# A two-layer expert kernel: the second layer's results added to the output by accumulating scatters, each waiting for the landing of the one before

## The chip, the cores and the metric

One core of a Trainium2 chip. The metric is the time in microseconds that the device needs for one execution of the program; the median of several runs is compared. The profile is one further execution, recorded by the hardware profiler.

## What is computed

The input is 16 images of 128 channels and 16x16 pixels, that is 4096 tokens of 128 features. Six blocks follow each other, each added to its input: an adaptive convolution, a box convolution, softmax attention, a first mixture of experts, linear attention, and a second mixture of experts. The change touches the last three. The reference for the second mixture, with the layer norm ahead of it and the addition behind it:

```python
B, S, D, F, E, K = (4, 512, 128, 512, 8, 2)
gate_logits = jnp.einsum('bsd,de->bse', x, Wg)
topv, topi = jax.lax.top_k(gate_logits, K)
w = jax.nn.softmax(topv, axis=-1)
gw = jnp.sum(w[..., None] * jax.nn.one_hot(topi, E, dtype=x.dtype), axis=-2)
y = jnp.zeros_like(x)
for e in range(n_experts):
    h = jax.nn.silu(jnp.einsum('bsd,df->bsf', x, W[e])) * jnp.einsum('bsd,df->bsf', x, V[e])
    y = y + gw[..., e:e + 1] * jnp.einsum('bsf,fd->bsd', h, W2[e])
...
t = t + _L3_ffn_ref(_ln_t(t), L3_ffn_Wg, L3_ffn_W, L3_ffn_V, L3_ffn_W2)
```

So every token goes to two of eight experts, and the two results are added with weights w1 = 1/(1+r) and w2 = r/(1+r), where r is the exponential of the difference of its two logits. The first mixture is the same with F = 256.

## The kernel before, in words

All tokens lie in SBUF as T, 32 tiles of 128 tokens by 128 features. Names of tensors begin with d_ for the first mixture, e_ for linear attention and f_ for the second mixture.

**First experts** (`experts` with `split` given, L2134). The routing has sorted the tokens into 71 tiles of 128 slots, each tile of one expert. Per tile TensorE transposes the normed rows, multiplies them with the gate and up weights in three passes (x high by w high, x high by w low, x low by w high, L2278 or L2281), transposes the hidden values (L2290) and multiplies with the down weights (L2299). ScalarE does the Silu and the copies out of PSUM, VectorE (DVE) the norm, the low part of x, the hidden product (L2389) and the copy of the result (L2395). GpSimd scatters each result tile to memory (L2228). SyncE loads the rows (L2187) in a ring of 12 buffers. Beside this the weights of the second mixture are split into high and low parts (`WeightSplit`, 16 pieces of 128x512): SyncE loads a raw piece (L1339), ScalarE rounds it to the high part (L1343), DVE subtracts (L1352). Piece n is handled in the round of tile n, so in the first 16 of the 71 tiles.

**Linear attention** (`linear_attention`, L1356) runs over 16 items of two tiles in a pipeline whose order on each engine is written out as a list of (lag, function). On DVE the list begins with `shifts`; `combine_first`, which adds the first mixture's results to T (L1589), stands fifth, ahead of `moments`. SyncE stores the finished tokens as rows for the second mixture (L1429), 16 stores, in a memory tensor of 130 columns: 128 features, mean and reciprocal deviation.

**Routing of the second mixture** (`route`, L1882): DVE finds the two best experts, counts, and builds for each of 71 tiles the list of tokens to gather and the list of places to scatter to. SyncE stores mean and deviation to the rows (L1954) and then loads the down weights (L1955). GpSimd issues the first two gathers (L1300). At the end DVE works out the two weights per token (L2118 to L2120).

**Second experts** (`experts` with `out` given) are like the first, with rows gathered by GpSimd (L1300, a ring of 4) and results scattered by GpSimd into a memory tensor `f_results` with two places per token (ring of 8). GpSimd's order is written out: gather n+4 ahead of scatter n-3. A gather waits for the norm of tile n+1, a scatter for the result of its tile; `result` on DVE waits for the landing of the scatter eight tiles back. When all scatters have landed, the results are loaded back in eight parts (L2212), the second ones scaled on ScalarE (L2368), added to T by products with the identity on TensorE (L2326, L2330), the first ones scaled and added on DVE (L2421), and the sums are stored to the output (L2216).

```python
for n in range(TILES_IN):
    if n + AHEAD < TILES_IN:
        gather(n + AHEAD)
    if n >= 3:
        scatter(n - 3)
```

Of the kernel before, what the change touches and what calls it, by code (L numbers as in the profile page):

```python
# [29 lines left out]
P = 128  # L30
# [1250 lines left out]
class Moe:  # L1281
# [5 lines left out]
    def __init__(self, nc, k, hidden, tag, streamed):  # L1287
        self.F = hidden
        self.tag = tag
        self.streamed = streamed  # L1290
        self.w_high, self.w_low = (k.sb(f"{tag}_{s}", [P, self.E, 2 * hidden], F32R) for s in ("w_high", "w_low"))
        if streamed is None:
            self.rows_dram = nc.dram_tensor(f"{tag}_token_rows", [TOK, C + 2], F32, kind="Internal").ap()
            self.weight = k.sb(f"{tag}_weight", [P, Moe.TOP, TILES])
        else:
            self.weight, self.scattered, self.cleared = streamed.weight, streamed.scattered, streamed.cleared
        self.y_dram = nc.dram_tensor(f"{tag}_results", [TOK * self.TOP, C], F32, kind="Internal").ap()
# [6 lines left out]
    def allocate_lists(self, k):  # L1304
# [3 lines left out]
        if self.streamed is None:  # L1308
            self.gather = k.sb(f"{tag}_gather", [P, self.SLOT_TILES], U32)
            self.scatter = k.sb(f"{tag}_scatter", [P, self.SLOT_TILES], U32)  # L1310
            self.xg = k.sb(f"{tag}_xg", [P, 4, C + 2])
# [7 lines left out]
class WeightSplit:  # L1319
# [15 lines left out]

    def load(self, sp, i):
# [19 lines left out]
def linear_attention(nc, top, wq_dram, wkv_dram, first, second):  # L1356
# [9 lines left out]
    with ExitStack() as ctx:  # L1366
# [47 lines left out]
        def _(sp):  # L1414
# [22 lines left out]
            sp.wait_ge(rows_stored, 16 * N)  # L1437
# [134 lines left out]
        def _(dve):  # L1572
# [77 lines left out]
            pipeline(dve, [(-2, shifts), (0, features), (1, sums), (2, normalise), (-4, combine_first), (-4, moments),  # L1650
# [220 lines left out]
def route(nc, top, moe, w_out_dram):  # L1871
# [17 lines left out]
    with ExitStack() as ctx:  # L1889
# [4 lines left out]
        stats = sb("row_stats", [P, TILES, 2])  # L1894
        moment = sb("moment", [P, 2, TILES])
        variance = sb("variance", [P, TILES])
# [39 lines left out]
        descending_ready, gather_ready = sem("descending_rd", "gather_rd")  # L1936
        gap_ready, ratio_ready, both_ready, count_ps, row_ready, table_ps = sem(
# [12 lines left out]
        @block.sync  # L1950
        def _(sp):
            rows = moe.rows_dram.rearrange("(p t) c -> p t c", p=P)
            sp.wait_ge(rstd_ready, 1)
            sp.dma_start(rows[:, :, C:C + 2], stats[:]).then_inc(stats_stored, 16)  # L1954
            sp.dma_start(moe.w_out[:], w_out_dram).then_inc(moe.weights_in, 16)  # L1955

        @block.gpsimd
        def _(pool):
# [24 lines left out]
            nc.gpsimd.iota(number[0:P // 2], pattern=[[1, TILES]], base=-MIDDLE, channel_multiplier=TILES, **whole)  # L1983
            nc.gpsimd.iota(number[P // 2:P], pattern=[[1, TILES]], base=1, channel_multiplier=TILES,
# [3 lines left out]
                           **whole).then_inc(up_to_ready, 1)  # L1988
            pool.wait_ge(stats_stored, 16)
# [5 lines left out]
        def _(act):  # L1995
# [5 lines left out]
            nc.scalar.activation(ratio[:], rank[:], ACT.Exp).then_inc(ratio_ready, 1)  # L2001
            act.wait_ge(consts_ready, 2)
# [34 lines left out]
        def _(dve):  # L2037
# [77 lines left out]
            step(nc.vector.scalar_tensor_tensor(target[:], target[:], 2.0, empty[:], ALU.mult, ALU.add))  # L2115
            nc.vector.scalar_tensor_tensor(moe.scatter[:], FOUND[:, 1, 0:SLOT_TILES], 0.0, target[:], ALU.not_equal, ALU.add)
            dve.wait_ge(ratio_ready, 1)
            step(nc.vector.tensor_scalar(moe.weight[:, 0], ratio[:], 1.0, None, ALU.add))  # L2118
            step(nc.vector.reciprocal(moe.weight[:, 0], moe.weight[:, 0]))
            nc.vector.tensor_tensor(moe.weight[:, 1], ratio[:], moe.weight[:, 0], ALU.mult)  # L2120


def experts(nc, top, moe, split=None, out=None, stale=None):
# [14 lines left out]
    with ExitStack() as ctx:  # L2138
# [4 lines left out]
        xn = sb("x_normed", [P, 4, C])  # L2143
        xT = sb("x_high", [P, 2, P], F32R)
# [5 lines left out]
        PARTS = 8  # L2150
        STEP = TILES // PARTS
        if out is not None:
            T = top.T
            ys = sb("ys", [P, TILES, moe.TOP, C])
            ys_in = sem(*(f"ys_in{i}" for i in range(PARTS)))
            scaled, summed, added, out_stored = sem("scaled", "summed", "added", "out_stored")
            SUM = lambda i: ps[:, (0, 1, 2, 3, 6, 4, 5, 7)[i], :]
        gathered = sem(*(f"gathered{b}" for b in range(XRING))) if streamed else moe.gathered
        stored = sem(*(f"stored{b}" for b in range(RING)))
        x_normed, xT_ps, x_high_ready, x_ready, gu_ps, silu_ready, h_ready, h_ps, hT_ready, y_ps, y_ready = sem(  # L2160
# [13 lines left out]
        if streamed:  # L2174
            @block.sync
            def _(sp):
# [28 lines left out]
        if out is not None:  # L2205
            @block.sync
            def _(sp):
                for b in range(RING):
                    sp.wait_ge(stored[b], 16 * ((TILES_IN - b + RING - 1) // RING))
                parts = moe.y_dram.rearrange("(p i t c) d -> i p t c d", t=STEP, p=P, c=moe.TOP)  # L2210
                for i in range(PARTS):
                    sp.dma_start(ys[:, i * STEP:(i + 1) * STEP], parts[i]).then_inc(ys_in[i], 16)  # L2212
                out_parts = out.rearrange("(i t p) c -> i p t c", t=STEP, p=P)
                for i in range(PARTS):
                    sp.wait_ge(added, i + 1)
                    sp.dma_start(out_parts[i], T[:, i * STEP:(i + 1) * STEP, :]).then_inc(out_stored, 16)  # L2216
                sp.wait_ge(out_stored, 16 * PARTS)

        @block.gpsimd
        def _(pool):  # L2220
# [4 lines left out]
            def scatter(n):  # L2225
                pool.wait_ge(y_ready, n + 1)
                at = xg[:, n % RING, C:C + 1].bitcast(U32) if streamed else moe.scatter[:, n:n + 1]
                nc.gpsimd.indirect_dma_start(  # L2228
                    moe.y_dram, bass.IndirectOffsetOnAxis(ap=at, axis=0),
                    y[:, n % RING, :], None, bounds_check=TOK * moe.TOP - 1,  # L2230
                    oob_is_err=False).then_inc(stored[n % RING], 16)
# [17 lines left out]
        def _(pe):  # L2249
# [69 lines left out]
            if out is not None:  # L2319
                pe.wait_ge(h_ready, TILES_IN)  # L2320
                pe.wait_ge(x_ready, TILES_IN)
                pe.wait_ge(hT_ready, TILES_IN)
                for i in range(PARTS):
                    if i == PARTS - 1:
                        pe.wait_ge(y_ready, TILES_IN)
                    nc.tensor.matmul(SUM(i), ident[:], T[:, i * STEP:(i + 1) * STEP, :].rearrange("p t c -> p (t c)"),  # L2326
                                     start=True, stop=False)
                for i in range(PARTS):
                    pe.wait_ge(scaled, i + 1)
                    nc.tensor.matmul(SUM(i), ident[:], ys[:, i * STEP:(i + 1) * STEP, 1, :],  # L2330
                                     start=False, stop=True).then_inc(summed, 1)

        @block.scalar
        def _(act):
# [20 lines left out]
            for n in range(TILES_IN + 1):  # L2355
# [6 lines left out]
                if split is not None and n < split.pieces:  # L2362
                    split.high_on_scalar(act, n)
            if out is not None:
                for i in range(PARTS):
                    act.wait_ge(ys_in[i], 16)
                    for t in range(i * STEP, (i + 1) * STEP):
                        ins = nc.scalar.activation(ys[:, t, 1], ys[:, t, 1], ACT.Copy, scale=moe.weight[:, 1, t:t + 1])  # L2368
                    ins.then_inc(scaled, 1)

        @block.vector
        def _(dve):
            def normed_x(n):
                dve.wait_ge(gathered[n % XRING], 16 * (n // XRING + 1))
                if n >= 4:
                    dve.wait_ge(xT_ps, n - 3)
                nc.vector.tensor_scalar(xn[:, n % 4, :], xg[:, n % XRING, 0:C], xg[:, n % XRING, STATS:STATS + 1],
# [13 lines left out]
            def result(n):  # L2391
# [3 lines left out]
                nc.vector.tensor_copy(y[:, n % RING, :], Y(n)).then_inc(y_ready, 1)  # L2395
# [6 lines left out]
            for n in range(TILES_IN + 2):  # L2402
# [10 lines left out]
                if split is not None and n < split.pieces:  # L2413
                    split.low(dve, nc.vector, n)
            if out is not None:
                for i in range(PARTS):
                    dve.wait_ge(ys_in[i], 16)
                    dve.wait_ge(summed, i + 1)
                    for j in range(STEP):
                        t = i * STEP + j  # L2420
                        ins = nc.vector.scalar_tensor_tensor(T[:, t, :], ys[:, t, 0], moe.weight[:, 0, t:t + 1],  # L2421
                                                             SUM(i)[:, j * C:(j + 1) * C], ALU.mult, ALU.add)
                    ins.then_inc(added, 1)
# [101 lines left out]
def program(nc, d, out):  # L2525

    Kit.used.clear()
    with ExitStack() as ctx:
# [20 lines left out]
        linear_attention(nc, top, d["lin_wq"], d["lin_wkv"], first, second)  # L2549
# [19 lines left out]
```

## Time and profile before

| | us |
|---|---|
| median of 3 runs | 795.34 (793.83 to 799.81) |
| profiled execution | 794.18 |
| its span, first to last instruction | 792.4 |
| PE (TensorE matmul) busy | 695.4 (88%) |
| DVE (VectorE) busy | 542.4 (68%) |
| ACT (ScalarE) busy | 417.0 (53%) |
| POOL (GpSimd) busy | 397.1 (50%) |
| mean granted TensorE clock | 0.966 of full speed |

Busy times leave out register, semaphore and DMA-issuing instructions. A chain of waits is followed back from the last instruction to whatever released it; "issue" in it is time for which the profile shows no cause. The time of a DMA there and in the lists of transfers runs from the start of the instruction that issues it to its landing. In a timeline the brackets say how long the engine was idle ahead of the instruction and what ended that. Stages, by the names that begin: first experts from about 324 to 449 us, linear attention from 451 to 535, routing from 535 to 563, second experts from 563 to 773, the end to 792.

### The profile page before, as it was taken

What the parts mean: (1) busy time and instruction counts of PE and PEld (TensorE: products, weight loads), DVE (VectorE), ACT (ScalarE), POOL (GpSimd) and SP (SyncE); (2) the same over time, 40 slices, a digit from 0 to 9 for tenths busy, and PEclk for the clock granted to TensorE, in tenths of its full rate; (3) what the DMA queues carried; (4) which work ended last, traced back from release to release, by engine and by line L of the source; (5) the groups of instructions that cost most, each with busy time, mean ns of one, the idle gap of its engine ahead of it and who ended that gap; (6) DMA issues with size and microseconds to landing.
All of it is one profiled execution on the core that took longest, in us unless ns stands there. A gap on an engine that the chain in (4) does not pass through costs nothing. (4 is left out here: it accounts for less than half of the span.)

```text
span 792.4 us, 17718 instructions
## 1 busy us (share of the span) xinstructions
PE 695.4 (88%) x5041; PEld 523.8 (66%) x5041; DVE 542.4 (68%) x1778; ACT 417.0 (53%) x1114; POOL 397.1 (50%) x457
## 2 busy tenths in 40 slices
PE   3797988988888988689999767789899999999996
PEld 1454765666666654467888546675688888888872
DVE  7654875899999986477777379978544544445434
ACT  2241436788888862366555377752244444444435
POOL 4600424478888875146666500003377677766740
PEclk9899899999999999899999899998899999999998
DMA  6200000011111122364333233115111111111209
GB/s 217 63 2 11 18 1 1 14 42 56 46 52 49 49 67 79 111 183 117 86 92 86 69 101 90 41 54 109 28 41 46 46 48 46 48 48 45 52 20 318
DMA packets 52745, 53.29 MB, mean 67 GB/s; under 512 B 13475, under 2 KB 41515, under 8 KB 52400
## 3 DMA queue, kind: packets, MB, share of 16 engines
q1 hardware_dynamic: 43216, 34.45, 15.2%
q0 software_dynamic: 8864, 17.46, 7.6%
q8 instruction: 47, 0.77, 0.4%
q14 instruction: 42, 0.34, 0.1%
q10 hardware_dynamic: 576, 0.27, 0.1%
HBM read 30.40 MB, written 18.47 MB: 62 GB/s over the span
## 5 line engine op out<-in xcount | busy, mean ns | idle before, releaser
L2389 DVE TENSOR_TENSOR f_h<-ps,f_silu 128x512 f32<-128x512 f32 x71 | 49.0, 691 | 95.9 <-ACT f_silu L2339 95.9
L2228 POOL DMA_INDIRECT d_results<-d_y,d_xg x71 | 70.9, 999 | 58.2 <-DVE d_y L2395 31.1
L2339 ACT ACTIVATE f_silu<-ps 128x512 f32<-128x512 f32 x71 | 42.4, 597 | 109.6 <-PE ps L2278 109.5
L2228 POOL DMA_INDIRECT f_results<-f_y,f_scatter x71 | 71.8, 1011 | 47.1 <-issue 33.0
L1300 POOL DMA_INDIRECT f_xg<-f_token_rows,f_gather x71 | 69.0, 972 | 41.9 <-issue 19.5
L1174 DVE TENSOR_REDUCE negmax<-ps 128x2 f32<-128x512 f32 x128 | 82.3, 686 | 9.7 <-PE ps L988 8.2
L881 ACT ACTIVATE X<-ps 128x512 f32<-128x512 f32 x128 | 69.7, 601 | 26.7 <-PE ps L1007 26.6
L1828 POOL DMA_INDIRECT d_rows<-d_row_buffers,d_slot x64 | 63.6, 994 | 25.6 <-issue 14.6
L2299 PE MATMUL ps<-f_w_out,f_hT 128*128 x568 | 75.3, 275 | 0.6 <-DVE f_y L2395 0.6
L2299 PEld LDWEIGHTS ps<-f_w_out,f_hT 128*128 128x128 f32 x568 | 69.1, 192 | 0.8 <-issue 0.8
L2278 PE MATMUL ps<-f_w_high,f_x_high 128*128 x142 | 50.4, 437 | 0.0
L1005 PE MATMUL ps<-qa,ka 32*128 32x256 f32 x256 | 40.0, 330 | 7.3 <-DVE qb L1180 4.5
L2339 ACT ACTIVATE d_silu<-ps 128x256 f32<-128x256 f32 x71 | 27.0, 380 | 36.7 <-PE ps L2281 36.7
L2299 PE MATMUL ps<-d_w_out,d_hT 128*128 x284 | 45.5, 283 | 0.0
L2278 PE MATMUL ps<-f_w_low,f_x_high 128*128 x142 | 45.2, 400 | 0.0
L2389 DVE TENSOR_TENSOR d_h<-ps,d_silu 128x256 f32<-128x256 f32 x71 | 29.9, 422 | 21.8 <-ACT d_silu L2339 21.8
L2278 PE MATMUL ps<-f_w_high,f_x_low 128*128 x142 | 44.4, 394 | 0.0
L2351 ACT ACTIVATE f_hT<-ps 128x512 f32<-128x512 f32 x71 | 42.9, 604 | 1.1 <-PE ps L2290 1.1
L2290 PE MATMUL ps<-ident,f_h 128*128 128x128 f32 x284 | 42.6, 273 | 0.1
L1961 POOL IOTA f_descending<- 128x8 f32 x1 | 0.1, 143 | 82.9 <-POOLq L1366 82.9
L1005 PEld LDWEIGHTS ps<-qa,ka 32*128 32x128 f32 x256 | 24.4, 184 | 24.4 <-DVE qb L1180 9.1
L357 PE MATMUL ps<-fmap,wdiag 128*64 128x256 f32 x288 | 35.9, 406 | 4.8 <-DVE wdiag L478 4.8
(367 smaller groups left out, 1933.9 us busy)
## 6 DMA issues: line engine op xcount, KB each, us to landing
d_xg<-d_rows SPq DMA_DIRECT2D x71, 66.0 KB, 1.9
d_row_buffers<-T SPq DMA_DIRECT2D x32, 128.0 KB, 2.4
f_raw<-in_f_in SPq DMA_DIRECT2D x16, 256.0 KB, 2.8
e_yg<-d_results SPq DMA_DIRECT2D x16, 256.0 KB, 2.6
f_ys<-f_results SPq DMA_DIRECT2D x8, 512.0 KB, 6.5
X<-in_x SPq DMA_DIRECT2D x4, 512.0 KB, 5.4
d_raw<-in_d_in SPq DMA_DIRECT2D x8, 256.0 KB, 2.7
f_token_rows<-T SPq DMA_DIRECT2D x16, 128.0 KB, 2.2
```

What stands on the lines that cost most here:

```text
L881: nc.scalar.activation(prob[:, h].rearrange("p t q -> p (t q)"), ps[:, h % 2, :], ACT.Exp, scale=SCALE).then_inc(prob_ready, 1)
L1005: nc.tensor.matmul(o, ka[rows, b, g, keys], qa[rows, b, g, :], start=True, stop=False)
L1174: nc.vector.tensor_reduce(negmax[:, :, h // HG, col:col + 1], ps[:, 2 + h % 2, :].rearrange("p (t k) -> p t k", t=2), AX_X, ALU.max, negat ...
L1300: nc.gpsimd.indirect_dma_start(self.xg[:, n % 4, :], None, self.rows_dram, bass.IndirectOffsetOnAxis(ap=self.gather[:, n:n + 1], axis=0)). ...
L1828: nc.gpsimd.indirect_dma_start(self.rows_dram, bass.IndirectOffsetOnAxis(ap=self.slot[:, b, c, t:t + 1], axis=0), self.rows[:, b, t, c, :] ...
L2228: nc.gpsimd.indirect_dma_start(moe.y_dram, bass.IndirectOffsetOnAxis(ap=at, axis=0), y[:, n % RING, :], None, bounds_check=TOK * moe.TOP - ...
L2278: ins = nc.tensor.matmul(o, x[:, n % 2, :], of_expert(w, n)[:, cols], start=(i == 0), stop=(i == len(passes) - 1))
L2290: ins = nc.tensor.transpose(HT(n)[:, c * P:(c + 1) * P], h[:, n % 2, c * P:(c + 1) * P], ident[:])
L2299: ins = nc.tensor.matmul(Y(n), hT[:, n % 2, c * P:(c + 1) * P], moe.w_out[:, bass.ds(e, 1), c, :].rearrange("p e c -> p (e c)"), start=(c ...
L2339: nc.scalar.activation(silu[:, n % 2, :], GATE(n), ACT.Silu).then_inc(silu_ready, 1)
L2351: nc.scalar.activation(hT[:, n % 2, :], HT(n), ACT.Copy).then_inc(hT_ready, 1)
L2389: nc.vector.tensor_tensor(h[:, n % 2, :], UP(n), silu[:, n % 2, :], ALU.mult).then_inc(h_ready, 1)
```

## The change

Results of the second mixture are no longer stored apart and summed at the end. The output is first filled with T: each store of rows in linear attention gets a second one to `out`. Each result tile is scaled by its slots' weights as it leaves PSUM, and GpSimd scatters it into `out` with an accumulating DMA. Before it issues scatter n, GpSimd waits for the landing of scatter n-1. The load, scaling, sums and stores at the end are gone.

For this the weights travel with the rows: the rows get 132 columns, with w1 and w2 - w1 behind the statistics; a slot's weight is w1 + second_choice * (w2 - w1), worked out on DVE per tile from the gathered row. The routing works out w1 on ScalarE as exp(-ln(1 + r)) and the difference on GpSimd, ahead of the gathers instead of at the end on DVE, and the store of the row values waits for them and stands behind the load of the down weights. Rows are numbered by tile and partition in the place of partition and tile.

Two more edits: the weight pieces are handled at tiles 3, 7, 11, ... 63 in the place of 0 to 15, and `combine_first` stands first in DVE's list in the place of fifth.

```diff
-            token_rows = second.rows_dram.rearrange("(p n t) c -> n p t c", p=P, t=2)
+            token_rows = second.rows_dram.rearrange("(n t p) c -> n p t c", p=P, t=2)
+            out_rows = out.rearrange("(n t p) c -> n p t c", p=P, t=2)
...
-                sp.dma_start(token_rows[n, :, :, 0:C], T[:, 2 * n:2 * n + 2, :]).then_inc(rows_stored, 16)
+                for rows in (token_rows[n, :, :, 0:C], out_rows[n]):
+                    sp.dma_start(rows, T[:, 2 * n:2 * n + 2, :]).then_inc(rows_stored, 16)
...
-            pipeline(dve, [(-2, shifts), (0, features), (1, sums), (2, normalise), (-4, combine_first), (-4, moments),
+            pipeline(dve, [(-4, combine_first), (-2, shifts), (0, features), (1, sums), (2, normalise), (-4, moments),
...
+    def piece_at(self, tile):
+        i, rest = divmod(tile - 3, 4)
+        return i if rest == 0 and 0 <= i < self.pieces else None
...
-            rows = moe.rows_dram.rearrange("(p t) c -> p t c", p=P)
-            sp.wait_ge(rstd_ready, 1)
-            sp.dma_start(rows[:, :, C:C + 2], stats[:]).then_inc(stats_stored, 16)
             sp.dma_start(moe.w_out[:], w_out_dram).then_inc(moe.weights_in, 16)
+            rows = moe.rows_dram.rearrange("(t p) c -> p t c", p=P)
+            sp.wait_ge(weight_ready, 2)
+            sp.dma_start(rows[:, :, C:C + 4], stats[:]).then_inc(stats_stored, 16)
...
+            pool.wait_ge(ratio_ready, 1)
+            pool.wait_ge(weight_ready, 1)
+            step(nc.gpsimd.tensor_tensor(weight_step, ratio[:], first_weight, ALU.mult))
+            nc.gpsimd.tensor_tensor(weight_step, weight_step, first_weight, ALU.subtract).then_inc(weight_ready, 1)
             pool.wait_ge(stats_stored, 16)
...
+            nc.scalar.activation(log_sum[:], ratio[:], ACT.Ln, bias=1.0).then_inc(log_sum_ready, 1)
+            act.wait_ge(log_sum_ready, 1)
+            nc.scalar.activation(stats[:, :, 2], log_sum[:], ACT.Exp, scale=-1.0).then_inc(weight_ready, 1)
...
-            step(nc.vector.scalar_tensor_tensor(target[:], target[:], 2.0, empty[:], ALU.mult, ALU.add))
-            nc.vector.scalar_tensor_tensor(moe.scatter[:], FOUND[:, 1, 0:SLOT_TILES], 0.0, target[:], ALU.not_equal, ALU.add)
-            dve.wait_ge(ratio_ready, 1)
-            step(nc.vector.tensor_scalar(moe.weight[:, 0], ratio[:], 1.0, None, ALU.add))
-            step(nc.vector.reciprocal(moe.weight[:, 0], moe.weight[:, 0]))
-            nc.vector.tensor_tensor(moe.weight[:, 1], ratio[:], moe.weight[:, 0], ALU.mult)
+            nc.vector.tensor_tensor(moe.scatter[:], target[:], empty[:], ALU.add)
+            nc.vector.tensor_scalar(moe.second_choice[:], FOUND[:, 1, 0:SLOT_TILES], 0.0, None, ALU.not_equal)
...
-                    if n - LEAD + 2 < split.pieces:
-                        split.load(sp, n - LEAD + 2)
+                    i = split.piece_at(n - RING + 1)
+                    if i is not None and i + 2 < split.pieces:
+                        split.load(sp, i + 2)
...
             def scatter(n):
                 pool.wait_ge(y_ready, n + 1)
...
+                if n >= 1:
+                    pool.wait_ge(stored[(n - 1) % RING], 16 * ((n - 1) // RING + 1))
+                nc.gpsimd.indirect_dma_start(
+                    out, bass.IndirectOffsetOnAxis(ap=moe.scatter[:, n:n + 1], axis=0),
+                    y[:, n % RING, :], None, bounds_check=TOK - 1, oob_is_err=False,
+                    compute_op=ALU.add).then_inc(stored[n % RING], 16)
...
-                if split is not None and n < split.pieces:
-                    split.high_on_scalar(act, n)
+                if split is not None and split.piece_at(n) is not None:
+                    split.high_on_scalar(act, split.piece_at(n))
...
+                if not streamed:
+                    if n >= 6:
+                        dve.wait_ge(y_ready, n - 5)
+                    nc.vector.scalar_tensor_tensor(
+                        w[:, n % 6:n % 6 + 1], xg[:, n % XRING, C + 3:C + 4], moe.second_choice[:, n:n + 1],
+                        xg[:, n % XRING, C + 2:C + 3], ALU.mult, ALU.add).then_inc(weighted, 1)
...
+                dve.wait_ge(weighted, n + 1)
+                nc.vector.tensor_scalar(y[:, n % RING, :], Y(n), w[:, n % 6:n % 6 + 1], None, ALU.mult).then_inc(y_ready, 1)
```

Also gone are, in `experts`, the loads and stores of SyncE, the sums of TensorE and DVE and the scaling of ScalarE that stood behind the last tile.

## Rows read from the trace of the kernel before

**Rows 1.** Busy time by stretch: stretch, length, then busy us per engine, granted clock.

```profile
core 0: us, PE busy (x) PEld busy (x) DVE busy (x) ACT busy (x) POOL busy (x), PEclk, DMA share, GB/s
460.00:490.00 30.00, 19.98 (x117) 16.38 (x116) 26.48 (x116) 24.72 (x80) 0.00 (x0) 1.00 0.29 84
575.00:765.00 190.00, 190.00 (x1273) 169.07 (x1272) 93.41 (x264) 83.87 (x200) 129.05 (x131) 1.00 0.18 46
```

**Rows 2.** The chain of waits that ended last, near its end: start, length, what.

```profile
768.26 0.30 DVE f_y L2395
...
768.61 0.71 issue
769.32 0.98 POOL f_results L2228
...
771.05 2.12 DMA f_results<-f_y,f_scatter
...
773.33 3.61 DMA f_ys<-f_results
```

**Rows 3.** GpSimd's timeline in the second experts: start, length, instruction, idle before it.

```profile
577.49 1.02 POOL L2228 DMA_INDIRECT f_results<-f_y,f_scatter  x1 [0.52 <-issue]
578.82 0.97 POOL L1300 DMA_INDIRECT f_xg<-f_token_rows,f_gather  x1 [0.30 <-issue]
580.33 1.01 POOL L2228 DMA_INDIRECT f_results<-f_y,f_scatter  x1 [0.55 <-issue]
```

**Rows 4.** The scatters' own instructions (min/median/max ns, first and last start), and their landing.

```profile
L2228 POOL DMA_INDIRECT f_results<-f_y,f_scatter x71: 980/1012/1033, 574.7 to 771.1; - x71
...
DMA to landing us min/median/max: 2.1/2.3/3.7
```

**Rows 5.** DMA issues: tensors, queue, count, size, median us from issue to landing.

```profile
f_w_out<-in_f_out SPq DMA_DIRECT2D x1, 2048.0 KB, 13.7
...
f_xg<-f_token_rows,f_gather POOLq DMA_INDIRECT x71, 2.6
...
f_token_rows<-f_row_stats SPq DMA_DIRECT2D x1, 32.0 KB, 8.2
```

**Rows 6.** Timelines of ScalarE, GpSimd and DVE in the first experts, and one line's instructions.

```profile
330.85 0.63 ACT L1343 ACTIVATE f_w_high<-f_raw 128x512 fp32r<-128x512 f32 x1 [3.45 <-DMA f_raw<-in_f_in]
...
335.49 1.49 POOL L2228 DMA_INDIRECT d_results<-d_y,d_xg  x1 [15.48 <-DVE d_y L2395]
...
365.23 0.98 POOL L2228 DMA_INDIRECT d_results<-d_y,d_xg  x1 [0.91 <-DVE d_y L2395]
...
396.26 0.98 POOL L2228 DMA_INDIRECT d_results<-d_y,d_xg  x1 [0.54 <-issue]
397.74 0.98 POOL L2228 DMA_INDIRECT d_results<-d_y,d_xg  x1 [0.50 <-issue]
...
400.15 0.38 ACT L2339 ACTIVATE d_silu<-ps 128x256 f32<-128x256 f32 x1 [0.64 <-PE ps L2281]
400.56 0.42 DVE L2389 TENSOR_TENSOR d_h<-ps,d_silu 128x256 f32<-128x256 f32 x1 [0.33 <-ACT d_silu L2339]
...
L1352 DVE TENSOR_TENSOR f_w_low<-f_raw,f_w_high x16: 672/692/752, 331.5 to 362.8; 128x512 fp32r<-128x512 f32 x16
```

**Rows 7.** DVE's timeline in the first rounds of linear attention.

```profile
458.56 1.26 DVE L1589 SCALAR_TENSOR_TENSOR T<-e_yg,d_weight,T 128x128 f32<-128x128 f32 x4
...
463.24 0.42 DVE L1614 SCALAR_TENSOR_TENSOR e_q<-e_q_exp,e_q_pos 128x256 f32<-128x256 f32 x1 [0.55 <-ACT e_q_pos L1485]
```

**Rows 8.** The row stores' instructions, and timelines of GpSimd and ScalarE in the routing.

```profile
L1429 SPq DMA_DIRECT2D f_token_rows<-T x16: 359/360/376, 479.0 to 531.7; - x16
...
535.50 0.14 POOL L1961 IOTA f_descending<- 128x8 f32 x1 [82.89 <-POOLq L1366]
...
541.68 0.23 ACT L2001 ACTIVATE f_ratio<-f_rank 128x32 f32<-128x32 f32 x1 [2.48 <-DVE f_rank L2054]
...
560.60 1.06 POOL L1300 DMA_INDIRECT f_xg<-f_token_rows,f_gather  x1 [18.34 <-DVE f_gather L2110]
```

More of the change, by code:

```diff
@@ L1292, in __init__ @@
         if streamed is None:
-            self.rows_dram = nc.dram_tensor(f"{tag}_token_rows", [TOK, C + 2], F32, kind="Internal").ap()
-            self.weight = k.sb(f"{tag}_weight", [P, Moe.TOP, TILES])
+            self.rows_dram = nc.dram_tensor(f"{tag}_token_rows", [TOK, C + 4], F32, kind="Internal").ap()
         else:
             self.weight, self.scattered, self.cleared = streamed.weight, streamed.scattered, streamed.cleared
-        self.y_dram = nc.dram_tensor(f"{tag}_results", [TOK * self.TOP, C], F32, kind="Internal").ap()
+        if streamed is not None:
+            self.y_dram = nc.dram_tensor(f"{tag}_results", [TOK * self.TOP, C], F32, kind="Internal").ap()
     def gather_rows(self, nc, n):
@@ L1353, in low, with linear_attention @@
                              ALU.subtract).then_inc(self.low_ready, 1)
-def linear_attention(nc, top, wq_dram, wkv_dram, first, second):
+def linear_attention(nc, top, wq_dram, wkv_dram, first, second, out):
     T, ps, ident = top.T, top.ps, top.ident
@@ L1436, in _ @@
                 store(n)
-            sp.wait_ge(rows_stored, 16 * N)
+            sp.wait_ge(rows_stored, 32 * N)
         @block.gpsimd
@@ L1893, in route @@
         logits = top.logits
-        stats = sb("row_stats", [P, TILES, 2])
+        stats = sb("row_stats", [P, TILES, 4])
         moment = sb("moment", [P, 2, TILES])
+        log_sum = sb("log_sum", [P, TILES])
         variance = sb("variance", [P, TILES])
@@ L1982, in _ @@
             pool.wait_ge(up_to_ready, 1)
-            nc.gpsimd.iota(number[0:P // 2], pattern=[[1, TILES]], base=-MIDDLE, channel_multiplier=TILES, **whole)
-            nc.gpsimd.iota(number[P // 2:P], pattern=[[1, TILES]], base=1, channel_multiplier=TILES,
+            nc.gpsimd.iota(number[:, 0:TILES // 2], pattern=[[P, TILES // 2]], base=-MIDDLE, channel_multiplier=1, **whole)
+            nc.gpsimd.iota(number[:, TILES // 2:], pattern=[[P, TILES // 2]], base=1, channel_multiplier=1,
                            **whole).then_inc(consts_ready, 1)
@@ L2143, in experts @@
         xn = sb("x_normed", [P, 4, C])
+        w = None if streamed else sb("slot_weight", [P, 6])
         xT = sb("x_high", [P, 2, P], F32R)
@@ L2149, in experts @@
         y = sb("y", [P, RING, C])
[L2150 to L2157, printed above, removed]
         gathered = sem(*(f"gathered{b}" for b in range(XRING))) if streamed else moe.gathered
         stored = sem(*(f"stored{b}" for b in range(RING)))
+        weighted = None if streamed else sem("weight_rd")[0]
         x_normed, xT_ps, x_high_ready, x_ready, gu_ps, silu_ready, h_ready, h_ps, hT_ready, y_ps, y_ready = sem(
@@ L2209, in _ @@
                     sp.wait_ge(stored[b], 16 * ((TILES_IN - b + RING - 1) // RING))
[L2210 to L2217, printed above, removed]
         @block.gpsimd
@@ L2226, in scatter @@
                 pool.wait_ge(y_ready, n + 1)
-                at = xg[:, n % RING, C:C + 1].bitcast(U32) if streamed else moe.scatter[:, n:n + 1]
+                if streamed:
+                    nc.gpsimd.indirect_dma_start(
+                        moe.y_dram, bass.IndirectOffsetOnAxis(ap=xg[:, n % RING, C:C + 1].bitcast(U32), axis=0),
+                        y[:, n % RING, :], None, bounds_check=TOK * moe.TOP - 1,
+                        oob_is_err=False).then_inc(stored[n % RING], 16)
+                    return
+                if n >= 1:
+                    pool.wait_ge(stored[(n - 1) % RING], 16 * ((n - 1) // RING + 1))
                 nc.gpsimd.indirect_dma_start(
-                    moe.y_dram, bass.IndirectOffsetOnAxis(ap=at, axis=0),
-                    y[:, n % RING, :], None, bounds_check=TOK * moe.TOP - 1,
-                    oob_is_err=False).then_inc(stored[n % RING], 16)
+                    out, bass.IndirectOffsetOnAxis(ap=moe.scatter[:, n:n + 1], axis=0),
+                    y[:, n % RING, :], None, bounds_check=TOK - 1, oob_is_err=False,
+                    compute_op=ALU.add).then_inc(stored[n % RING], 16)
             if streamed:
@@ L2318, in _ @@
             nc.disable_value_cache = False
[L2319 to L2331, printed above, removed]
         @block.scalar
@@ L2361, in _ @@
                     copy_h(n - 1)
-                if split is not None and n < split.pieces:
-                    split.high_on_scalar(act, n)
[L2364 to L2369, printed above, removed]
+                if split is not None and split.piece_at(n) is not None:
+                    split.high_on_scalar(act, split.piece_at(n))
         @block.vector
@@ L2394, in result @@
                     dve.wait_ge(stored[n % RING], 16 * (n // RING))
[L2395 removed]
+                if streamed:
+                    nc.vector.tensor_copy(y[:, n % RING, :], Y(n)).then_inc(y_ready, 1)
+                    return
+                dve.wait_ge(weighted, n + 1)
+                nc.vector.tensor_scalar(y[:, n % RING, :], Y(n), w[:, n % 6:n % 6 + 1], None, ALU.mult).then_inc(y_ready, 1)
             for n in range(2):
@@ L2412, in _ @@
                     normed_x(n + 4)
[L2413 to L2423, printed above, removed]
+                if split is not None and split.piece_at(n) is not None:
+                    split.low(dve, nc.vector, split.piece_at(n))
 class Top:
@@ L2548, in program @@
                 experts(nc, top, first, WeightSplit(nc, Kit(nc, running), second, d["f_in"]), stale=stale)
-        linear_attention(nc, top, d["lin_wq"], d["lin_wkv"], first, second)
+        linear_attention(nc, top, d["lin_wq"], d["lin_wkv"], first, second, out)
         with ExitStack() as layer:
```

6 lines of the change are left out of this document (5 added, 1 removed).

## The prediction

> **What bounds the kernel now.** I read the busy times by stretch first, then the chain of waits at the end, then GpSimd's timeline, and only then the stages that the smaller edits touch.
>
> The second experts run from about 565 to 768 us and are bound by TensorE: in 190 us of that stage PE is busy for 190, DVE for 93, ScalarE for 84, and the granted clock is 1.00 [rows 1]. GpSimd alternates a gather and a scatter there, one of each every 2.84 us (577.49 to 580.33 [rows 3]); 71 scatters begin between 574.7 and 771.1 us [rows 4], so 196.4 / 70 = 2.81 us per tile. No scatter waits for another; each waits for its tile's result only.
>
> After the last tile comes a tail in which everything is in series: the last scatter (771.05, landed 2.12 us later), the load of all results (773.33), scaling, sums on PE, sums on DVE, the store of the output [rows 2]. From the landing at 773.2 to the end of the span at 792.4 that is 19.2 us. The profiled execution took 794.18 us, 1.8 more than its span; the median of the three runs is 795.34, so my sum, made against 794.18, stands 1.2 us below that scale, far inside its range.
>
> **1. The tail goes.** Load, scaling, 16 products, 32 DVE sums and eight stores vanish, and nothing takes their place except the landing of the last scatter. Gain: 19.2 us, and nothing late hides behind it, as SyncE's last waits are then for those landings alone.
>
> **2. The scatters become a chain.** Scatter n may not start before scatter n-1 has landed. The price per tile is the time T from the start of a scatter on GpSimd to its landing, plus the time from the semaphore to the start of the next. The second part is in the chain of waits: a result ready at 768.56 starts its scatter at 769.32, that is 0.76, nearly all of it (0.71) issue [rows 2]; I take 0.80 with the second wait that now stands ahead of it. So the period is c = T + 0.8.
>
> What is queued behind the waiting scatter on GpSimd is the gather five tiles further on. It is issued 0.30 us after the scatter and takes 0.97 [rows 3], so it lies inside the scatter's flight (1.01 + 0.30 + 0.97 = 2.28). The two instructions with their gaps fill 2.83 us, a floor for c. The gather of tile n+4 follows scatter n-4, and the result of tile n+4 isn't wanted before scatter n+4, eight periods later (over 22 us); from its first gather (560.60 [rows 8]) to its scatter (574.7 [rows 4]) tile 0 needed 14.1, with everything cold. So gathers are late for TensorE but not for the chain, and what TensorE loses costs nothing more.
>
> T is the unknown: no accumulating transfer is in this trace. Plain scatters of the same 128 rows land after 2.1 us at least, 2.3 in the median [rows 4]. The lower bound is therefore T = 2.1: the adding costs nothing. An accumulating transfer has to read the rows from device memory as well as write them. The nearest row that reads 128 such rows there is the gather, 2.6 us [rows 5], whose instruction takes 0.97, so 1.63 us of flight. The upper bound is a read in series with the whole write: 1.63 + 2.3 = 3.9. I take 2.9: the gather's 2.6, as the reads of both operands can go side by side, and 0.3 for the instruction, which has a second read to describe per row (a third of its 1.01, an estimate). Then c = 3.7 us, 0.9 above what TensorE needs.
>
> The Trainium skill ("DMA: Bandwidth & Descriptors", Anatomy of one DMA, SWDGE path) puts a GpSimd DMA at about 2.0 us fixed plus bytes over 436 GB/s, most of it the receipt of the write; for 64 KB that is 2.15 us, an estimate from that page, and an added read would change it little. The plain scatters agree nearly (2.3 against 2.15); by it the time would come to 621.6 + 71 x 2.15 = 774 (the formula is worked out below). The other way speaks "Collectives: The Full Stack" (The bandwidth ceiling): a reduction in the DMA engine is slow because it reads two sources, two descriptors per chunk, at half the rate of a copy. No run here shows either for an accumulating scatter.
>
> **3. The weight pieces spread out.** In the first experts ScalarE stands for 3.45 us until 330.85, waiting for the first raw piece, with tile 1 queued behind. Then the pieces come one per tile: 14 periods from 335.49 to 365.23 are 2.12 us each, while undisturbed tiles take 1.48 (396.26 to 397.74) [rows 6]. Without pieces there: 14 x 0.64 = 9.0, and 3.45, together 12.5 us. At every fourth tile a piece now adds 0.63 us on ScalarE, which idles 0.64 per tile, and 0.69 on DVE, which idles 0.33 [rows 6]: an overhang of 0.36, which can cost between nothing and 16 x 0.36 = 5.8 us. As two tiles are in flight I take 1.5. Gain 11 us, between 6.5 and 12.5. SyncE is no hindrance: a piece's load now stands behind a tile load that is due anyway, and has seven tiles to land.
>
> **4. At nothing.** Moving the first combination to the front of DVE's round changes no work: it puts 1.26 us of sums ahead of the first shift and may fill waits like the 0.55 us at 463.24 [rows 7]; between -1.3 and +1.3, taken 0. The 16 further stores to the output lie under that stage: SyncE begins the last store of rows at 531.7 and issues one in 0.36 us, and the next stage begins at 535.5 [rows 8], 3 us later; without that cover they would cost 16 x 0.36 = 6 us at the most. In the routing, the weights move to ScalarE and GpSimd: the ratio is there at 541.9, GpSimd idles 18.34 us ahead of the first gather at 560.60 [rows 8], and two products of 128x32 fit into that; DVE's four operations fewer lie behind the list of the gathers and end nobody's wait. The store of the row values now queues behind the 2 MB of weights: these start at about 535.6, take 13.7, then 8.2 us for the values [rows 5] gives 557.5. The cover is some 2 us; if it is gone, the gathers start that much later, by 8 us if the two slow each other down fully. Per tile DVE gets a product of 128x1 and a scaling in the place of a copy: both lie in the half of the stage in which DVE idles (93 of 190 busy [rows 1]).
>
> **The sum.** First scatter 574.7 - 11 = 563.7. Then 70 periods of T + 0.8, the last landing T, 0.1 to the end, and 1.8 outside the span: 563.7 + 56.0 + 71 T + 1.9 = 621.6 + 71 T. With T = 2.9: 827.5. In parts: 794.2 - 19.2 - 11 + 70 x (3.70 - 2.81) + 0.8 = 827, so the chain costs 62 and its two gains are 30.
>
> **The rivals.**
> A, the other side: the adding is nearly free and the scatter lands like a plain one. T = 2.3 gives 785, T = 2.1 gives 771, faster. It decides below T = 2.43, where 621.6 + 71 T meets 794.2. For it: the chain at plain durations is 3.1 us, only 0.3 above TensorE's 2.81, and tail and pieces pay for 0.43. Against it: a read from device memory must come in somewhere, and the gather's median is above 2.43.
> B, a tie: T between 2.34 and 2.56 (a gather's landing or just under, no longer instruction) gives 787 to 803.
> C, read and write in series, or rows added one behind another: T from 3.5 to 3.9 and above, 870 to 898 and more. For it: 128 rows on 16 engines are eight additions on each, and nothing here shows that they overlap.
> D, TensorE falls to its lower clock level, now that it waits 0.9 us per tile. In the stage before, it was busy for 20 of 30 us at a granted 1.00 [rows 1], less than the 2.84 / 3.7 = 77% here; so unlikely. At half the clock a tile would need up to 5.6 us, TensorE would be the bound again, and the time up to 565 + 71 x 5.6 + 10 = 970.
> E, the chain doesn't bind at all: that needs T under 2.0, which is under the shortest plain landing; it goes into A.
>
> **How the numbers follow.** Forecast (T 2.56 to 3.5) 0.45, C 0.22, A 0.17, B 0.12, D 0.04. The likeliest is 827; its own range is 803 to 870. The range for 8 in 10 is 776 (T about 2.17) to 905 (T about 4.0), which leaves out the cheap end of A, the worst of C, and D. One per cent, 8 us, is about what a measurement of this kernel can tell from no change. Faster by over 1% (under 787): A, 0.17. Within 1%: B, 0.12. Slower: forecast, C and D, 0.71.
>
> **What would show it.** In the profile of the changed kernel: every scatter after the first handful starts 0.8 us after the landing of the one before, and the wait named ahead of it is a DMA's; period 3.7 us (2.9 would be A, 4.4 and more C); PE busy about three quarters of the stage at a granted clock of 1.00; the span ends with a landing, no load of results; the first experts' scatters run at 1.48 us from the start and end some 11 us earlier. The forecast is wrong if scatters still wait for results of the tile, if the landing is under 2.43 us, or if the chain's end lies on PE.

## The result, and the profile after

The changed kernel takes 866.24 us in the median (865.99 to 867.48); the kernel before, measured beside it, 795.27. The ratio is 1.088 with a 95% interval of 1.0837 to 1.0923: slower, by more than twice what was forecast (827), though inside the range (776 to 905). The profiled execution took 866.18 us with a span of 864.2.

First the chain of waits of the changed kernel in the middle of the second experts (start, length, what). It answers to [rows 2], where the chain ran over TensorE until the last tile.

```profile
678.71 3.43 DMA out_tokens<-f_y,f_scatter
682.14 0.02 issue
682.16 0.02 POOLq L2236
682.18 0.04 issue
682.23 0.03 POOLq L2237
682.25 0.76 issue
683.02 3.30 DMA out_tokens<-f_y,f_scatter
```

In this stretch nothing else is on the path: a landing, 0.88 us until the next scatter starts, and the next landing. The 0.88 is 682.14 to 683.02; two waits are passed in it (the one for the landing, and the one for the tile's result, which had long been there), and 0.76 of it is issue.

GpSimd's timeline over the same stretch answers to [rows 3].

```profile
678.71 1.58 POOL L2237 DMA_INDIRECT out_tokens<-f_y,f_scatter  x1 [1.29 <-DMA out_tokens<-f_y,f_scatter]
680.60 0.99 POOL L1300 DMA_INDIRECT f_xg<-f_token_rows,f_gather  x1 [0.30 <-issue]
683.02 1.58 POOL L2237 DMA_INDIRECT out_tokens<-f_y,f_scatter  x1 [1.43 <-DMA out_tokens<-f_y,f_scatter]
```

The releaser of a scatter is now a DMA, the one before. The scatter's own instruction has grown from 1.01 to 1.58 us. The gather lies inside the flight, as forecast. Next the scatters' instructions (min/median/max ns, first and last start) and their landing in us, against [rows 4]:

```profile
L2237 POOL DMA_INDIRECT out_tokens<-f_y,f_scatter x71: 1552/1582/1637, 562.5 to 861.0; - x71
...
DMA to landing us min/median/max: 2.7/3.3/4.7
```

From the first to the last start are 298.5 us, a period of 298.5 / 70 = 4.26 us, where it was 2.81. The landing has gone from 2.3 to 3.3 us in the median. Taken scatter by scatter, the period divides into 3.33 us from start to landing and 0.94 us from a landing to the next start, both in the mean of the 70 links.

Busy time by stretch answers to [rows 1]: stretch, length, busy us by engine, granted clock.

```profile
460.00:490.00 30.00, 21.52 (x138) 18.85 (x138) 29.00 (x132) 23.75 (x79) 0.00 (x0) 1.00 0.36 104
575.00:765.00 190.00, 142.09 (x845) 116.73 (x845) 67.60 (x220) 63.68 (x133) 113.23 (x88) 0.96 0.24 31
```

TensorE is busy for 142 us of 190 where it was busy for all: it waits. The granted clock is 0.96, where it was 1.00. Now the last steps of the chain, and the first experts' scatters:

```profile
856.65 2.70 DMA out_tokens<-f_y,f_scatter
...
859.46 1.50 issue
860.97 1.55 POOL out_tokens L2237
```

```profile
L2230 POOL DMA_INDIRECT d_results<-d_y,d_xg x71: 975/977/999, 330.8 to 435.8; - x71
```

The kernel ends with a scatter; the 19.2 us of load, sums and store are gone. The first experts' scatters run at (435.8 - 330.8) / 70 = 1.50 us from the start, against 2.12 in the first fourteen before and 1.48 undisturbed [rows 6].

In my own terms: first scatter at 562.5 in the place of 563.7 (-1.2); period 4.264 in the place of 3.70, times 70 (+39.5); last landing, end and what lies outside the span 5.2 in the place of 4.8 (+0.4). 827.5 - 1.2 + 39.5 + 0.4 = 866.2. The whole error is in the period.

### The profile page after: what moved, and what is told of

It reads as the page before. It is cut to its first block and busy times, and to the rows that moved or that the text cites. A ratio compares the mean times of both kernels' runs of the same rounds, so it can differ in the third digit from the quotient of the medians.

```text
span 864.2 us, 17732 instructions
## 1 busy us (share of the span) xinstructions
PE 697.8 (81%) x5009; PEld 522.2 (60%) x5009; DVE 543.8 (63%) x1814; ACT 418.2 (48%) x1084; POOL 437.6 (51%) x459
## 3 DMA queue, kind: packets, MB, share of 16 engines
q0 software_dynamic: 16816, 17.54, 11.3%
## 5 line engine op out<-in xcount | busy, mean ns | idle before, releaser
L2237 POOL DMA_INDIRECT out_tokens<-f_y,f_scatter x71 | 112.3, 1581 | 109.9 <-DMA out_tokens<-f_y,f_scatter 85.4
L2370 DVE SCALAR_TENSOR_TENSOR f_slot_weight<-f_xg,f_second_choice 128x1 f32<-128x1 f32 x71 | 15.6, 220 | 173.9 <-DMA f_xg<-f_token_rows,f_gather 169.8
L2308 PE MATMUL ps<-f_w_out,f_hT 128*128 x568 | 80.0, 287 | 0.6 <-DVE f_y L2395 0.6
L2277 PE MATMUL ps<-ident,f_x_normed 128*128 128x128 f32 x71 | 21.3, 300 | 68.9 <-DVE f_x_low L2379 68.9
L2308 PEld LDWEIGHTS ps<-f_w_out,f_hT 128*128 128x128 f32 x568 | 73.4, 202 | 1.0 <-issue 0.8
L2277 PEld LDWEIGHTS ps<-ident,f_x_normed 128*128 128x128 f32 x71 | 10.0, 141 | 92.9 <-DVE f_x_normed L2373 89.1
L2287 PE MATMUL ps<-f_w_high,f_x_high 128*128 x142 | 53.1, 456 | 0.0
L2341 ACT ACTIVATE f_x_high<-ps 128x128 fp32r<-128x128 f32 x71 | 19.6, 276 | 64.6 <-PE ps L2277 64.5
L2347 ACT ACTIVATE f_hT<-ps 128x512 f32<-128x512 f32 x71 | 42.5, 598 | 11.3 <-PE ps L2299 11.3
L2299 PE MATMUL ps<-ident,f_h 128*128 128x128 f32 x284 | 44.8, 281 | 0.1
```

The costliest lines, as they stand in the source:

```text
L2237: nc.gpsimd.indirect_dma_start(out, bass.IndirectOffsetOnAxis(ap=moe.scatter[:, n:n + 1], axis=0), y[:, n % RING, :], None, bounds_check=T ...
L2287: ins = nc.tensor.matmul(o, x[:, n % 2, :], of_expert(w, n)[:, cols], start=(i == 0), stop=(i == len(passes) - 1))
L2299: ins = nc.tensor.transpose(HT(n)[:, c * P:(c + 1) * P], h[:, n % 2, c * P:(c + 1) * P], ident[:])
L2308: ins = nc.tensor.matmul(Y(n), hT[:, n % 2, c * P:(c + 1) * P], moe.w_out[:, bass.ds(e, 1), c, :].rearrange("p e c -> p (e c)"), start=(c ...
L2347: nc.scalar.activation(hT[:, n % 2, :], HT(n), ACT.Copy).then_inc(hT_ready, 1)
```

## The experiments

What made the period 4.26: waiting as such, or adding? Two factors, so the two missing cells of a table of four were run, with the same wait, gathers and tiles.

**A plain scatter in the chain.**

```diff
-                    y[:, n % RING, :], None, bounds_check=TOK - 1, oob_is_err=False,
-                    compute_op=ALU.add).then_inc(stored[n % RING], 16)
+                    y[:, n % RING, :], None, bounds_check=TOK - 1, oob_is_err=False).then_inc(stored[n % RING], 16)
```

> The scatter writes instead of adding (the sum of a token's two results is left out); its wait for the landing of the one before stays. Theory 'reading back': the added read and the longer instruction make the landing 3.4 us where a plain one is 2.3, so this has a period of 2.3 + 0.8 = 3.1 us and takes about 562.5 + 70 x 3.1 + 2.3 + 2 = 784 us. Rival 'chain alone': waiting for any landing, plain or adding, costs what was seen, period 4.26 us, about 866 us.

Measured: 800.1 us against 796.2, ratio 1.0047 (1.0007 to 1.0087). Neither number: near the first theory, 16 us above it.

```profile
L2237 POOL DMA_INDIRECT out_tokens<-f_y,f_scatter x71: 980/1012/1033, 557.4 to 789.5; - x71
...
DMA to landing us min/median/max: 2.1/2.3/3.7
```

The period is (789.5 - 557.4) / 70 = 3.32, not 3.1: from a landing to the next start pass 0.94 us in the mean (0.88 in the median) and not 0.80, and the landing is 2.38 in the mean where its median is 2.29. So even if adding cost nothing the chain would not have paid: it eats all of the tail and the pieces. (The profiled execution, 794.10 us, was the fastest of ten, and its first scatter came 5.1 us earlier than in the changed kernel; the period is what the comparison rests on.)

**An adding scatter without the chain.**

```diff
-                if n >= 1:
-                    pool.wait_ge(stored[(n - 1) % RING], 16 * ((n - 1) // RING + 1))
                 nc.gpsimd.indirect_dma_start(
-                    out, bass.IndirectOffsetOnAxis(ap=moe.scatter[:, n:n + 1], axis=0),
-                    y[:, n % RING, :], None, bounds_check=TOK - 1, oob_is_err=False,
+                    moe.y_dram, bass.IndirectOffsetOnAxis(ap=moe.scatter[:, n:n + 1], axis=0),
+                    y[:, n % RING, :], None, bounds_check=TOK * moe.TOP - 1, oob_is_err=False,
...
```

(and, not shown, the 32 stores that fill the two places and the list that names them)

> The scatters still add, but into a memory tensor with two places per token (filled beforehand by 32 more stores), so that none needs to wait for another; the final sum of the two places is left out. Theory 'reading back': without the wait the landing no longer counts, but GpSimd's own time does, 1.58 + 0.30 + 0.99 + 0.55 = 3.42 us per tile, above TensorE's 2.84: about 562.5 + 70 x 3.42 + 3.3 + 2 = 807 us. Rival 'chain alone': TensorE's pace, 2.84 us, comes back, about 767 us.

Measured: 788.1 us, ratio 0.9873 (0.9815 to 0.9931); the period is what counts here, as the final sum is left out. Scatters run from 564.5 to 781.8, 3.10 us each. In GpSimd's timeline there is no gap but the shortest:

```profile
682.42 1.58 POOL L2237 DMA_INDIRECT f_results<-f_y,f_scatter  x1 [0.30 <-DVE f_y L2395]
684.31 0.99 POOL L1300 DMA_INDIRECT f_xg<-f_token_rows,f_gather  x1 [0.30 <-DVE f_x_normed L2373]
685.60 1.59 POOL L2237 DMA_INDIRECT f_results<-f_y,f_scatter  x1 [0.30 <-issue]
```

So GpSimd itself became the bound, at 1.58 + 0.30 + 0.99 + 0.30 = 3.17 us (3.19 from scatter to scatter as long as gathers stand between them; the last seven periods, which have none, bring the mean to 3.10). The theory's 3.42 had taken 0.55 for the second gap, which is a wait for the tile's result and goes when GpSimd is late. The same wait stands in the prediction's floor of 2.83 us for the two plain instructions.

**Neither adding nor chain.** The two edits together, without the 32 filling stores, as nothing is added.

> Plain scatters into the two places, none waits for another, the final sum left out. Both theories: TensorE's pace of 2.84 us per tile, 562.5 + 70 x 2.82 + 2.3 + 2 = 764 us. If it were slower, something else in the new second experts (weights per slot, wider rows) would cost time.

Measured: 762.7 us, ratio 0.955 (0.9481 to 0.9619); scatters from 563.4 to 759.7, 2.80 us each. As expected: the weights per slot and the wider rows cost nothing.

| period of the scatters, us | not chained | chained |
|---|---|---|
| plain | 2.80 | 3.32 |
| adding | 3.10 | 4.26 |

Adding alone costs 0.30 us per tile, the chain alone 0.52, both 1.46. Together they cost more than their sum: unchained, most of the longer instruction lies in GpSimd's idle time and the longer flight behind other work; in the chain both are paid in full.

**The pieces alone, in the kernel before.**

```diff
-                if split is not None and n < split.pieces:
-                    split.high_on_scalar(act, n)
+                if split is not None and split.piece_at(n) is not None:
+                    split.high_on_scalar(act, split.piece_at(n))
```

(and the same on DVE and SyncE, as in the change)

> The kernel before with the weight pieces at every fourth tile alone. Theory: the first scatter of the second experts came 12.2 us earlier in the changed kernel, and 11 to 12 of it are the pieces, so this takes about 783 us. Rival: the earlier start came from the new order of the routing or of the linear attention, and this stays within 3 us of 795.

Measured: 784.8 us against 796.2, ratio 0.9831 (0.9768 to 0.9893): 11 us, as the theory says. The first scatter of the second experts comes at 563.8, 10.9 us earlier than in [rows 4].

**Is it the gather beside the flight?** The last three scatters of the changed kernel, which have no gather beside them, landed in 2.7 us.

```diff
-        nc.gpsimd.indirect_dma_start(
-            self.xg[:, n % 4, :], None, self.rows_dram,
-            bass.IndirectOffsetOnAxis(ap=self.gather[:, n:n + 1], axis=0)).then_inc(self.gathered[n % 4], 16)
+        at = n % TILES * P
+        nc.sync.dma_start(self.xg[:, n % 4, :], self.rows_dram[at:at + P, :]).then_inc(self.gathered[n % 4], 16)
```

(issued in SyncE's program, with the same waits)

> The changed kernel, still adding and chained, but each tile's 128 rows are loaded by SyncE from consecutive rows, without a gather on GpSimd (the choice of the tokens is left out; sizes and waits stay). Theory 'own price': the adding scatter's landing, 3.3 us in the median and 3.45 in the mean, is its instruction of 1.58 and a flight of its own, and the period stays at 4.2 us or more, about 862 us. Rival 'gather beside': the gather issued in the scatter's flight delays it; then the landing falls to the 2.7 us of the last two scatters, which had none beside them, the period to 3.5 and the time to about 813 us.

Measured: 862.1 us, ratio 1.0826 (1.078 to 1.0872); period (862.7 - 563.8) / 70 = 4.27.

```profile
L2236 POOL DMA_INDIRECT out_tokens<-f_y,f_scatter x71: 1542/1552/1662, 563.8 to 862.7; - x71
...
DMA to landing us min/median/max: 2.7/3.3/5.3
```

The landing is the same 3.3 us without a gather on GpSimd. SyncE's loads still ran beside many of these scatters, but the last of them starts at 793.1, and the 14 scatters with rows that begin after 797 landed in 3.0 to 3.4 us with no load beside them.

```profile
L1301 SPq DMA_DIRECT2D f_xg<-f_token_rows x71: 319/319/432, 548.9 to 793.1; - x71
```

The changed kernel's own trace says the same: its last gather starts at 830.2, and the three full scatters from 836.7 on landed in 3.27 to 3.32 us. So the rival falls. (The profile puts 52 of GpSimd's waits here down to a tile's result. These results were done about 30 us before in the median, and in the median a scatter starts 0.83 us behind a landing, so it is the landing that they waited for.)

What sets the last three apart is that their tiles are empty. The packets of one full scatter of the changed kernel (836.67 to 840.81) and of one of the last three (853.12 to 856.64); the size classes add up from left to right:

```profile
DMA packets 144, 0.07 MB, mean 16 GB/s; under 512 B 16, under 2 KB 144, under 8 KB 144
...
DMA packets 144, 0.00 MB, mean 0 GB/s; under 512 B 144, under 2 KB 144, under 8 KB 144
```

And those of one full scatter of the plain chained kernel (771.31 to 774.43):

```profile
DMA packets 32, 0.07 MB, mean 21 GB/s; under 512 B 16, under 2 KB 16, under 8 KB 32
```

The same bytes go as 128 packets of one row each where they are added (the 16 under 512 B come on top), and as 16 packets of eight rows where they are only written. That this is the reason for the longer flight is not shown.

> The same with plain scatters in the place of adding ones, still chained (choice of tokens and sum left out). Theory 'own price': landing 2.3 to 2.5 us, period 3.2 to 3.3, about 795 us as with the gathers. Rival 'gather beside': landing 2.1, period 2.9, about 770 us.

Measured: 801.8 us, ratio 1.0072 (1.0045 to 1.0099), period (800.7 - 564.5) / 70 = 3.37, landing 2.3 in the median. As with the gathers: without them the plain scatter is no faster either.

**Do instruction and flight grow with the rows?** Half of each tile, adding and plain.

```diff
-                    out, bass.IndirectOffsetOnAxis(ap=moe.scatter[:, n:n + 1], axis=0),
-                    y[:, n % RING, :], None, bounds_check=TOK - 1, oob_is_err=False,
+                    out, bass.IndirectOffsetOnAxis(ap=moe.scatter[0:P // 2, n:n + 1], axis=0),
+                    y[0:P // 2, n % RING, :], None, bounds_check=TOK - 1, oob_is_err=False,
```

> The changed kernel, adding and chained, with only the first 64 of each tile's 128 result rows scattered (the other half is left out). To be read against the plain half. An adding scatter's surcharge over a plain one is 0.57 us of instruction (1.58 against 1.01) and 0.43 of flight (3.3 - 1.58 = 1.72 against 2.3 - 1.01 = 1.29). Theory 'one read's latency': the instruction's surcharge is per row and halves to 0.29, the flight's is one read from memory and stays at 0.4. Rival 'row after row': the flight's halves as well, to 0.2. Period near 3.6 us by the first, 3.4 by the second; time near 820 or 805 us.

> Plain chained scatters of the first 64 rows of each tile (the other rows and the sum are left out). Both theories: an instruction between 0.5 and 1.0 us, a flight of 1.2 to 1.3, a landing of 1.8 to 2.2 us and TensorE's pace or just above it, 765 to 790 us. It is the measure for the adding half.

Measured: 843.4 us adding (ratio 1.0599, 1.0552 to 1.0647) and 799.0 plain (1.0042, 1.0009 to 1.0075): both well above what was expected. The instructions and landings of the adding half, then of the plain half:

```profile
L2237 POOL DMA_INDIRECT out_tokens<-f_y,f_scatter x71: 1407/1444/1512, 562.4 to 838.1; - x71
...
DMA to landing us min/median/max: 2.5/3.0/4.4
```

```profile
L2237 POOL DMA_INDIRECT out_tokens<-f_y,f_scatter x71: 905/931/962, 566.8 to 796.7; - x71
...
DMA to landing us min/median/max: 2.0/2.2/4.0
```

The instruction's surcharge for adding is 1.44 - 0.93 = 0.51 us at 64 rows and 1.58 - 1.01 = 0.57 at 128: nearly all of it is there whatever the rows. Both theories had it halved, which was wrong. The flight's surcharge is 0.29 us at 64 rows ((3.0 - 1.44) - (2.2 - 0.93)) and 0.43 at 128, between the two theories.

Eleven of the 71 tiles of the changed kernel and of the plain chained one are empty or filled in part, which shows more. The flight, from the end of the instruction to the landing (three empty and 60 full scatters, in the median; single scatters between):

| rows in the tile | 0 | 7 | 16 | 43 | 65 | 66 | 82 | 115 | 118 | 128 |
|---|---|---|---|---|---|---|---|---|---|---|
| flight adding, us | 1.15 | 1.23 | 1.48 | 1.53 | 1.66 | 1.67 | 1.71 | 1.73 | 1.72 | 1.74 |
| flight plain, us | 1.10 | 1.13 | 1.35 | 1.12 | 1.15 | 1.16 | 1.19 | 1.22 | 2.52 | 1.28 |

With no row at all the adding instruction is still 0.57 us longer (1.55 against 0.98), but its flight is longer by 0.05 us only. So the instruction's surcharge does not depend on rows that are written, and the flight's comes with the rows, though not in proportion to them: it is 0.4 to 0.5 us from 43 rows on, but for the one long plain flight at 118.

**The kernel before with both smaller edits.**

> The kernel before with the two smaller edits, pieces at every fourth tile and the first combination at the front of the round. Theory: the pieces give 11 us and the round about 1, so about 783 us, faster than both kernels. Rival: the round costs at its start what it saves later, and this equals the pieces alone, 785 us.

Measured: 783.7 us against 795.9, ratio 0.9862 (0.9833 to 0.9891). It beats both kernels. Its scatters end at the same 759.7 us as those of the plain scatters without chain and final sum, whose profiled execution took 764.07 us where this one took 783.06: the tail is worth 19.0 us, which agrees with the 19.2 read off the trace. From the 784.8 of the pieces alone 783.7 can't be told apart.

**The round alone.**

```diff
-            pipeline(dve, [(-2, shifts), (0, features), (1, sums), (2, normalise), (-4, combine_first), (-4, moments),
+            pipeline(dve, [(-4, combine_first), (-2, shifts), (0, features), (1, sums), (2, normalise), (-4, moments),
```

> The kernel before with the new place of the first combination alone. Theory: 0 to 1.5 us faster, 794 us. Rival: the first shift comes later by one combination, 1.3 us slower, 797 us.

Measured: 794.8 us against 795.9, ratio 0.9995 (0.997 to 1.0021). No difference that this measurement can tell.

## Why the prediction was right in direction and wrong in size

- **The tail, 19.2 us.** Right: 19.0 between two kernels whose scatters end at the same instant.
- **The chain sets the pace.** Right: every step of the chain of waits above is a landing and a restart, and TensorE's busy time fell to 75% of the stage, as the forecast named; the granted clock was 0.96, where it had named 1.00. Rival D (the lower clock level) didn't come, and TensorE was never the bound.
- **"I take 2.9".** This is the step that failed, a term of the sum that was mis-sized. It was built of the gather's 2.6 (instruction 0.97, flight 1.63) and 0.3 for the second read in the instruction, so 1.27 and 1.63. The runs show 3.33 in the mean: 1.58 for the instruction and 1.74 of flight, 0.31 and 0.11 too little, together 70 x 0.426 = 29.8 us of the 39.5. Behind the 0.3 stood the idea that the instruction's surcharge goes by the row, and a third was a guess; the half tiles and the empty ones show 0.5 to 0.57 us that has little to do with the rows.
- **"I take 0.80" for the restart.** The second mis-sized term. It is 0.88 in the median, behind two waits where 0.76 stood behind one, and 0.94 in the mean, as six scatters started only 1.2 to 1.7 us after the landing before them (the last is in the chain above, with 1.50 us of issue). That is 70 x 0.138 = 9.7 us, the rest of the 39.5. Why those six were late isn't shown.
- **The lower bound T = 2.1 and rival A.** The plain scatters that landed in under 2.2 us, in the kernel before and in the plain chained one, are all of tiles that are empty or filled in part; full tiles took 2.2 at the least and 2.3 in the median. And a chain adds up means: with a landing of 2.38 and a restart of 0.94 rival A's price was too low as well, as landing like a plain one gave 800 and not 785.
- **"Gathers are late for TensorE but not for the chain."** Right, but the margin was argued badly. DVE works in order and stands waiting for the gather of tile n+4 ahead of the result of tile n-1, so the slack is three scatters and not eight. It was enough: from the second scatter on, each result was done at least 2.2 us ahead of its scatter, 6.6 in the median. (The profile puts five waits, 11.3 us, down to results; but for the first scatter's those results had been done for over 5 us, and the scatters start 0.83 to 0.96 us after a landing.)
- **The pieces, 11 us.** Right: 11 us by themselves. Their overhang was taken as 1.5 us; 70 x (1.50 - 1.48) is 1.4.
- **At nothing.** The round is nothing measurable. The row values landed in 7.7 us behind weights that landed in 7.4, and the first gather started 25.1 us after the routing began (522.28 to 547.36), as before (535.5 to 560.6): the cover held.

Two rules stood in the prediction. The one of the Trainium skill ("DMA: Bandwidth & Descriptors", Anatomy of one DMA, SWDGE path) gave 2.15 us for such a DMA, an estimate; plain scatters landed in 2.3, adding ones in 3.3, so here the measurement decides and the fit isn't to be used for adding. The other, also of the Trainium skill ("Collectives: The Full Stack", The bandwidth ceiling), has a reduction in the DMA engine read two sources, at half the rate of a copy. Here the flight as a whole grew from 1.29 to 1.72 us, by a third, and the part of it beyond the flight of an empty tile from 0.19 to 0.57; adding is dearer, but a factor of two can't be read from single scatters of 64 KB.

What stays open: why some landings take 4 us and more (4.7 at most here, 5.3 with loads by SyncE), why six restarts were late, and what makes the flight's surcharge: a half tile of 64 rows showed 0.29 us, a whole tile with 65 rows in it 0.50. A version that chains only tiles which can share a token was not tried.

## What to carry to other kernels

A chain in which each transfer waits for the landing of the last costs landing plus restart per step, here 3.33 + 0.94 us in the mean, and the landing still took 2.7 where a tile was empty; compare that with the pace of the stage, by means and not by medians, before counting what the transfers save. Count the issuing engine's own instruction too: an adding scatter was 0.57 us longer, and even without the chain that alone made GpSimd the bound. When a change has several parts, the small ones may be worth keeping by themselves: spreading the weight pieces was 11 us, and with the new round order, which by itself is worth nothing measurable, the kernel before ran in 783.7.

## What the runs showed that I had not expected

- An adding scatter's instruction on GpSimd takes 1.58 us against 1.01 at 128 rows and 1.44 against 0.93 at 64: a surcharge of about half a microsecond that hardly depends on the rows, and is there in full for a tile with none.
- Halving the rows of a plain scatter took only 0.1 us off its landing (2.3 to 2.2), and the chained period stayed at 3.28 us ((796.7 - 566.8) / 70).
- The 2 MB of weights landed in 7.4 us, where they took 13.7 beside the store of the row values [rows 5].
